# Joining the second attention's output projection and the router into one pipelined stage, and changing the operands of the weight unpacking

### What does this kernel compute?

```
w_gu   = unpack_fp4(gate_up_packed) * gate_up_scales        # and the same for down
...
o      = attention(layernorm(x))                            # heads, divided by their softmax sums
x      = x + layernorm(o @ Wo + bo)                         # the merge
flat   = layernorm(x)
logits = flat @ Wr + router_bias                            # 64 experts
out    = x + layernorm(shared_experts(flat) + routed_experts(flat, logits))
```

### What does the change do?

Unpacking: the scales are first copied to float32 times a constant on ScalarE, and the VectorE instruction with two operands and a scalar becomes a product of two tensors, float16 magnitudes times float32 scales.

`merge_heads` (its second use) and `route` become `merge_route`, one stage of ten unrolled rounds. In round i the projection works on chunk i, the normalisation for the router on chunk i-1, transposes and logits on chunk i-2. On TensorE a tile's 12 matmuls and a group of 8 transposes take turns. The normalised tokens are written by ScalarE (before: VectorE). The logits of a chunk's four tiles lie in one PSUM bank and are read by one VectorE instruction (before: four). The tokens are loaded from x2 chunk by chunk, so X isn't held in SBUF during the attention; x3 is stored and not loaded by this stage. The multiplications, splits and sums are otherwise those of before.

```diff
     units = [("gate_up", i) for i in range(QUARTERS)] + [("main", i) for i in range(NB)] + [("rest", 0)]
     with ExitStack() as ctx:
         a = Phase(nc, ctx, tag)
         mag = a.sb("mag", [P, 2, MOST // 2], I32)
         sign = a.sb("sign", [P, MOST // 2], I32)
         wf = a.sb("wf", [P, 2, MOST], F32)
+        scaled = [a.sb(f"scaled{i}", shape, F32) for i, shape in enumerate(([P, 2 * INTER], [P, NB, D], [P, NR, D]))]
+        s_sc = a.sem("scales")
...
-                    nc.vector.scalar_tensor_tensor(of(unit, wf[:, n % 2, :]), vals, FS * 2.0 ** 14, scale_of(unit),
-                                                   ALU.mult, ALU.mult).then_inc(s_wf, 1)
+                    dve.wait_ge(s_sc, {"gate_up": 1, "main": 2, "rest": 3}[kind])
+                    nc.vector.tensor_tensor(of(unit, wf[:, n % 2, :]), vals, scale_of(unit), ALU.mult).then_inc(s_wf, 1)
...
             def _(act):
+                act.wait_ge(*loaded)
+                nc.scalar.activation(scaled[0][:, :], scales[0][:, :], ACT.Copy, scale=FS * 2.0 ** 14).then_inc(s_sc, 1)
+                for i in range(1, 3):
+                    nc.scalar.activation(scaled[i][:, :, :], scales[i][:, :, :], ACT.Copy, scale=FS * 2.0 ** 14
+                                         ).then_inc(s_sc, 1)
...
-
-
+def merge_route(nc, tag, ident16, eps_col, OT, SM, RS, w_out, b_out, w_r, b_r, X2, shared, WE, lg, X3, XN, XT):
...
+                def heads_in(c):
+                    after(sp, s_lo, (c - 1) * KD)
+                    if c * CH >= LAST:
+                        sp.wait_ge(s_rd, 16)
...
+                def tokens_in(c):
+                    after(sp, s_xf, (c - 1) * TPC)
+                    after(sp, s_x3[c % 2], 16 * (c // 2))
+                    sp.dma_start(xr[:, c % 2, :, :], X2[:, c * TPC:(c + 1) * TPC, :]).then_inc(s_xr[c % 2], 16)
+
+                def rows_in(c):
+                    after(sp, s_wl, 3 * c)
+                    for i in range(3):
+                        sp.dma_start(stage[:, i, :], shared[i][:, c, :]).then_inc(s_st[i], 16)
...
+                for i in range(NCH + 2):
+                    if valid(i + 2):
+                        heads_in(i + 2)
+                    c = i - 2
+                    if valid(c):
+                        sp.wait_ge(s_xT, (c + 1) * BANKS)
+                        sp.dma_start(XT[:, c, :], xT[:, c % 2, :, :, :].rearrange("p a k n -> p (a k n)")
+                                     ).then_inc(s_xt[c % 2], 16)
+                    if valid(i):
+                        sp.wait_ge(s_X, (i + 1) * TPC)
+                        sp.dma_start(X3[:, i * TPC:(i + 1) * TPC, :], xr[:, i % 2, :, :]).then_inc(s_x3[i % 2], 16)
+                    c = i - 1
+                    if valid(c):
+                        sp.wait_ge(s_lo2, (c + 1) * TPC)
+                        sp.dma_start(XN[c * CH:(c + 1) * CH, :].rearrange("(t p) w -> p t w", p=P),
+                                     xn[:, c % 2, :, :, :].rearrange("p t a d -> p t (a d)")).then_inc(s_xn[c % 2], 16)
+                    if valid(i + 1):
+                        rows_in(i + 1)
+                        tokens_in(i + 1)
...
+                def turn(c, b):
+                    if b == 0:
+                        pe.wait_ge(s_lo2, (c + 1) * TPC)
+                    after(pe, s_xT, c * BANKS + b - 1)
...
+                def logits(c, t):
+                    if t == 0:
+                        pe.wait_ge(s_wlo, KD + 1)
+                        pe.wait_ge(s_xT, (c + 1) * BANKS)
+                        after(pe, s_lg, c - 1)
+                    for j, (wp, xp, k) in enumerate(mms):
+                        last = nc.tensor.matmul(pL[:, c % 2, t * E:(t + 1) * E], xT[:, c % 2, xp, k, t * P:(t + 1) * P],
+                                                Wr[wp][:, k, :], start=(j == 0), stop=(j == len(mms) - 1))
+                    last.then_inc(s_L, 1)
...
+                pe.wait_ge(s_wlo, KD)
+                for i in range(NCH + 2):
+                    for t in range(TPC):
+                        if valid(i):
+                            product(i, t)
+                        if valid(i - 2):
+                            turn(i - 2, t)
+                    if valid(i - 2):
+                        for t in range(TPC):
+                            logits(i - 2, t)
...
+                def shifted(c):
+                    act.wait_ge(s_var, c + 1)
+                    nc.scalar.activation(sd[:, :], vb[:, :], ACT.Sqrt, bias=eps_col[:, 0:1]).then_inc(s_sd, 1)
+                    act.wait_ge(s_rs, 2 * (c + 1))
+                    for t in range(TPC):
+                        nc.scalar.activation(y[:, c % 2, t, :], y[:, c % 2, t, :], ACT.Identity, bias=off[:, t:t + 1],
+                                             scale=rs[:, t:t + 1]).then_inc(s_z, 1)
+
+                def normal(c):
+                    act.wait_ge(s_var2, c + 1)
+                    nc.scalar.activation(sd2[:, :], vb2[:, :], ACT.Sqrt, bias=eps_col[:, 0:1]).then_inc(s_sd2, 1)
+                    act.wait_ge(s_rs2, 2 * (c + 1))
+                    after(act, s_lo2, c * TPC)
+                    after(act, s_xn[c % 2], 16 * (c // 2))
+                    after(act, s_pT, (c - 1) * BANKS)
+                    for k in range(TPC):
+                        nc.scalar.activation(xf[:, k, :], xr[:, c % 2, k, :], ACT.Identity, bias=off2[:, k:k + 1],
+                                             scale=rs2[:, k:k + 1]).then_inc(s_xf, 1)
+                        if k >= 1:
+                            normal_high(c, k - 1)
+                    normal_high(c, TPC - 1)
+
...
+                for i in range(NCH + 2):
+                    for k in range(KD):
+                        if valid(i + 1):
+                            high(i + 1, k)
+                        if valid(i - 2):
+                            turned(i - 2, k)
+                    if valid(i):
+                        rows_high(i)
+                        shifted(i)
+                    if valid(i - 1):
+                        normal(i - 1)
...
+                for i in range(NCH + 2):
+                    for t in range(TPC):
+                        if valid(i + 1):
+                            scaled(i + 1, t)
+                        if valid(i):
+                            last = projected(i, t)
+                    if valid(i):
+                        variance(last, st, tmp, vb, s_var)
+                    if valid(i - 1):
+                        dve.wait_ge(s_X, i * TPC)
+                        for k in range(TPC):
+                            last = steps.did(nc.vector.bn_stats(st2[:, k, :], xr[:, (i - 1) % 2, k, :]))
+                    if valid(i):
+                        scale(i, s_z, s_sd, sd, rs, tmp, off, s_rs)
+                    if valid(i - 1):
+                        variance(last, st2, tmp2, vb2, s_var2)
+                    if valid(i):
+                        for j in range(3):
+                            dve.wait_ge(s_wh, 3 * i + j + 1)
+                            nc.vector.scalar_tensor_tensor(WE[j][1][:, i, :], stage[:, j, :], WS, WE[j][0][:, i, :],
+                                                           ALU.mult, ALU.subtract).then_inc(s_wl, 1)
+                    if valid(i - 1):
+                        scale(i - 1, s_xf, s_sd2, sd2, rs2, tmp2, off2, s_rs2)
+                    c = i - 2
+                    if valid(c):
+                        dve.wait_ge(s_L, (c + 1) * TPC)
+                        nc.vector.scalar_tensor_tensor(lg[:, c * TPC:(c + 1) * TPC, :],
+                                                       pL[:, c % 2, 0:TPC * E].rearrange("p (t e) -> p t e", e=E), 1.0 / WS,
+                                                       br[:, :].unsqueeze(1).to_broadcast([P, TPC, E]), ALU.mult, ALU.add
+                                                       ).then_inc(s_lg, 1)
...
+                low(0)
+                for i in range(NCH + 2):
+                    if valid(i + 1):
+                        low(i + 1)
+                    if valid(i):
+                        pool.wait_ge(s_xr[i % 2], 16 * (i // 2 + 1))
+                        for t in range(TPC):
+                            pool.wait_ge(s_z, i * TPC + t + 1)
+                            nc.gpsimd.tensor_tensor(xr[:, i % 2, t, :], xr[:, i % 2, t, :], y[:, i % 2, t, :], ALU.add
+                                                    ).then_inc(s_X, 1)
+                    c = i - 1
+                    if valid(c):
...
+                            pool.wait_ge(s_hi2, c * TPC + k + 1)
+                            nc.gpsimd.tensor_tensor(xn[:, c % 2, k, 1, :], xf[:, k, :], xn[:, c % 2, k, 0, :],
+                                                    ALU.subtract).then_inc(s_lo2, 1)
...
         with ExitStack() as tokens:
             X = tokens.enter_context(nc.sbuf_tensor("X", [P, NT, D], F32))
             loaded = load_tokens(nc, "x2_in", X, X2)
-            QK1 = dram("qk1", [2, 2 * D, N], F16)
```

(230 more changed lines are left out.)

79 lines of the change are left out of this document (10 added, 69 removed).

### What did one profiled run look like?

How to read it: one execution, slowest core, us unless ns; L and a number is a source line. 1 busy time by engine, 2 the same in 40 slices (tenths; PEclk the granted TensorE clock), 3 DMA queues, 4 the chain that set the end, 5 groups by cost and what they waited for, 6 DMA issues and landing times. The chain is left out here.

```text
span 3497.3 us, 54544 instructions
## 1 busy us (share of the span) xinstructions
PE 2845.7 (81%) x16808; PEld 1315.9 (38%) x16808; DVE 2074.3 (59%) x4159; ACT 1417.7 (41%) x2046; POOL 883.8 (25%) x1083
## 2 busy tenths in 40 slices
PE   6688888550999999579979999998643699999888
PEld 3233333110444444234423333332223345666333
DVE  5688888388333333143336666664556577776786
ACT  3266666422223222133325555555324313765232
POOL 0012112144122223133321111111543101222762
PEclk9799999775999999789979999999875799999999
DMA  4311111460000000312233222222646403987542
GB/s 141 92 40 46 41 47 44 99 151 0 1 24 12 12 12 24 127 58 108 100 95 75 64 69 70 71 68 54 171 143 227 161 37 135 315 308 278 194 155 97
DMA packets 236809, 346.74 MB, mean 99 GB/s; under 512 B 97575, under 2 KB 132007, under 8 KB 228112
## 3 DMA queue, kind: packets, MB, share of 16 engines
q1 hardware_dynamic: 220320, 307.60, 28.6%
q0 software_dynamic: 15360, 30.26, 2.9%
q10 hardware_dynamic: 1008, 7.34, 0.5%
HBM read 242.78 MB, written 122.16 MB: 104 GB/s over the span
## 5 line engine op out<-in xcount | busy, mean ns | idle before, releaser
L792 DVE TENSOR_REDUCE b_mx<-b_pS 128x1 f32<-128x512 f32 (+3 forms) x1536 | 787.9, 553 | 271.3 <-PE b_pS L675 205.5
L757 ACT ACTIVATE b_pt<-b_pA 128x1024 bf16<-128x1024 f32 (+7 forms) x768 | 580.3, 808 | 523.7 <-PE b_pA L697 517.5
L675 PE MATMUL b_pS<-b_ks,b_qs 96*128 96x512 bf16 (+7 forms) x1536 | 488.7, 341 | 107.2 <-DVE b_mx L792 64.1
L654 POOL TENSOR_SCALAR_AFFINE_SELECT b_pt<-b_pt 128x256 bf16<-128x256 bf16 (+1 forms) x512 | 202.2, 407 | 961.7 <-ACT b_pt L757 961.6
L711 PE MATMUL b_pO<-b_pt,b_vt 128*33 128x512 f32 (+7 forms) x2304 | 383.3, 440 | 0.2
L697 PE MATMUL b_pA<-b_qs,b_ks 97*128 97x512 f16 (+7 forms) x1536 | 371.9, 328 | 3.6 <-ACT b_pt L757 3.5
L1948 PE MATMUL m_pG<-m_xT,we 128*128 128x512 f16 x1536 | 345.4, 382 | 6.8 <-DMA m_xT<-xnt 6.8
L1408 PE MATMUL d_pG<-d_xT,d_Wg 128*128 128x512 bf16 x1408 | 316.8, 388 | 15.0 <-DVE d_hf L1287 14.1
L675 PEld LDWEIGHTS b_pS<-b_ks,b_qs 96*128 96x128 bf16 (+1 forms) x1536 | 148.4, 97 | 454.2 <-DVE b_mx L792 338.9
L444 PE MATMUL a_pQ<-a_xT,a_W 128*128 128x512 f16 (+1 forms) x1024 | 228.8, 384 | 2.4 <-DVE a_xT L305 1.7
L679 PE MATMUL b_pS<-identb,mask_qk 128*128 128x128 bf16 x1024 | 230.1, 225 | 0.0
(11 more groups left out here) (262 smaller groups left out, 3778.9 us busy)
## 6 DMA issues: line engine op xcount, KB each, us to landing
qk<-a_qk SPq DMA_DIRECT2D x24, 1024.0 KB
b_qs<-qk SPq DMA_DIRECT2D x128, 128.0 KB, 2.7
b_ks<-qk SPq DMA_DIRECT2D x128, 128.0 KB, 2.8
ot<-b_ot SPq DMA_DIRECT2D x128, 128.0 KB
c_at<-ot SPq DMA_DIRECT2D x64, 256.0 KB, 4.9
c_rb<-rs SPq DMA_DIRECT2D x64, 256.0 KB, 7.1
m_ws<-in_L_ffn_Wg SPq DMA_DIRECT2D x64, 256.0 KB
m_ws<-in_L_ffn_Wu SPq DMA_DIRECT2D x64, 256.0 KB
```

What stands on the lines that cost most here:

```text
L654: nc.gpsimd.affine_select(out=diag, in_=diag, compare_op=ALU.is_ge, fill=0.0, base=0, pattern=[[0, 2], [1, P]], channel_multiplier=-1).the ...
L675: last = nc.tensor.matmul(pS[:, slot, 0:w], qs[u][0:KR, a, i * P:(i + 1) * P], ks[u][0:KR, a, half * CH:half * CH + w], start=True, stop=n ...
L757: nc.scalar.activation(pt[:, n % RINGP, :, 0:w], pA[:, n % 2, :, 0:w], ACT.Exp, scale=scale).then_inc(s_exp, 1)
L792: nc.vector.tensor_reduce(mx[:, half, a, i:i + 1], pS[:, (u * USES + idx) % 2, 0:w], AX.X, ALU.max).then_inc(s_mx, 1)
```

### What were the times without the change?

| | |
|---|---|
| median of 3 runs | 3495.14 us (3491.59 to 3500.09) |
| profiled execution: time / span | 3499.03 / 3497.3 us |
| granted TensorE clock, mean over the span | 0.912 |
| busy: PE, DVE, ACT, POOL | 2845.7, 2074.3, 1417.7, 883.8 us |
| DVE L1172, scaling in `unpack` | 43.2 us in 7 instructions |
| PE L961, matmuls of both merges | 115.3 us for hi in 384 (first and second), idle before them 134.8 us |

### What was expected?

It took hand-offs between engines, no engine being full, to bound the rounds: 30 + 19 + 24 + 6 x 32.5 + 36 = 304 us, 14 less than 318, so 3481 us, between 3458 and 3506.

### Faster or slower?

Faster: a run takes 1.0% less time than it did.

The changed kernel takes 3458.82 us (median of 4 runs, 3454.73 to 3464.13) against 3496.01 us (4 runs, 3491.59 to 3500.09): a ratio of 0.9895, 95% interval 0.9876 to 0.9913, or 37 us less (30 to 43). The profiled execution took 3464.13 us, with a span of 3462.4 us.

A forecast was written before the change was run, and what follows sets the result against it.

The forecast's parts named there:

- The break goes: Between merge and router's stage: the 26 us across the barrier vanish, less two rounds of filling.
- A loop of waits sets the full round: Joined stage: VectorE's last scale, ScalarE, four GpSimd subtractions, transposes between products, VectorE again; about 32.5 us a round.
- the full round: Joined stage: 7 us wait, three times transposes and product, some 13 us of VectorE; 32.5 against 32.8 a chunk before.
- The sum of 304 us: Attention's end to mixture: 30 + 19 + 24 + 6 x 32.5 + 36 = 304 us, 14 less than 318.
- The start: From the attention's end until the first matmul: 30 us, as in the kernel before.
- VectorE's tail: End of each full round: VectorE's statistics, scales and weight splits, some 13 us.
- Draining: End of the joined stage, last stores included: 36 us.
- rounds 0 and 1: The joined stage's first two rounds, which fill it: 19 and 24 us.
- Unpacking gives nothing: Unpacking's 8.28 us scaling stays held by GpSimd's subtraction; nothing counted, one chance in seven of gaining 15 to 25 us.
- The clock as the way to a loss: TensorE idles some 10 us a round, clock falls to 0.5, later products take twice as long; kernel 3508 us; slower 0.20.
- Rounds of 37 us: Full rounds in the slow-clock case: they make 331 us for the stretch and 3508 us for the kernel.

### Why was the prediction right in direction and too small?

The main cause: the projection's rounds and the router's rounds now overlap. So projection work fills the break of 26 us between the stages, and each of the two parts works, on another chunk, while the other one waits. Together with an earlier start it shortens the way from the attention to the mixture from 318.9 to 287.7 us, 31 of the 37 us by which the medians differ. By the stage's windows the break (26 us) is gone, the start is 4 us shorter, and the rounds, filling and draining included, take 260.4 us, against 128 + 134 = 262 for the two stages before: the shorter full rounds pay for filling and draining, and little more. When the overlap was taken out of the changed kernel, so that the tokens had to be loaded again for the second half, it took 3502.6 us, more than the kernel before: the break was back with 28 us, the projections' pass was 10 us longer than before, and the way from the first transposes to the mixture 14 us, most of it by the normalisation on ScalarE (1.8 us a chunk).

- **The break goes: right.** The prediction took 26 us away and paid two rounds of filling for them. With the two passes one after the other and the break only filled by loading and normalising chunk 0 ahead, 24 us net vanished up to the first transposes (33 us of idle time, less 9 us by which the products before them took longer); 11.6 came back behind them, and the kernel took 3476.0 us. So about half of the stage's gain, 17 of 31 us with the earlier start, can be had without overlapped rounds. How the other 14 us split between a smoother passage and shorter rounds isn't settled by these runs.
- **A loop of waits sets the full round: right.** The prediction named the loop of VectorE's last scale, ScalarE, four GpSimd subtractions, transposes, products, VectorE again. In the changed kernel TensorE waited 12.8 us in each round and VectorE 11 us. With the transposes put behind the four products, and ScalarE's order to match, the round went from 30.65 to 23.5 us, and the kernel to 3416.2 us.
- **The sum of 304 us: the step that failed, by its sizes; the stage took 286.1.** The prediction charged the rounds with filling and draining 274 us, 12 more than both stages had taken; they took 260.4. The start, taken over as 30 us, took 25.7. In detail: the full round was put at 7 us to the transposes, 12 us for three transposes and products, and some 13 us of VectorE's work behind, 32.5 with rounding up. The round shown in the trace has 7.1, 11.9 and 11.5 us, and the mean of six is 30.65: together they are 11.1 us shorter than forecast. It is VectorE's tail that was over-sized: its statistics, scales and splits follow one another without idle time, and the square root on ScalarE costs it nothing, since it falls beside the second set of statistics. The start is shorter because the new stage asks for the heads ahead of the softmax sums and the bias. With the old order alone put back the first matmul stood at 31.0 instead of 27.3 us after the attention's last copy. Draining was put at 36 us and took 32.0; rounds 0 and 1 at 43 and took 44.5. Of 18 us missed, 11 are the full rounds, 4 the start and 4 the drain, less 1.5 for rounds 0 and 1.
- **Unpacking gives nothing: right.** VectorE's product of float16 and float32 lasts 8.28 us and ends 2.96 us after GpSimd's subtraction, like the old form; without GpSimd beside it either lasts 3.09 us. With the old unpacking alone put back the ratio to the kernel before was the same 0.9895, and unpacking took 77.8 us in both.
  The Trainium skill, page "SBUF — State Buffer", section "Who interferes with whom", says that a VectorE instruction with two SBUF inputs contends with a GpSimd instruction that reads SBUF, and that the later one is blocked until the other ends. The 8.28 us agree; the rule names no width of an operand, and both forms were held alike.
- **The clock as the way to a loss: it acted, but cost little.** After the wait of 12.8 us the first four matmuls took 1.91 us, four later ones 1.03. From the first transposes to VectorE's read of that product it is 5.8 us, and 3.0 for each of the two after it: some 3 us a round. The granted clock was 0.51 in the first 5.3 us after that wait (1.2 GHz) and 1.00 in the 6 us of products behind them (2.4 GHz). Rounds of 37 us, as the prediction feared, would have needed the later products to run slowly too.

The medians differ by 6 us more than the stage. In the profiled pair 3.5 us lie before the stage, where the first attention's merge, whose code is unchanged, waited 34.6 us before its first matmul in one profile and 30.7 in the other; over all seven profiles this wait varies between these two. The rest isn't traced to a place.

### What carries over to other kernels?

When two stages over the same chunks are joined, cost the round as a closed loop: from an engine's last instruction of one round over every hand-off to that engine's next. The length of that loop, not the work, is the period; an engine's queue order decides it, so put what waits for the previous round behind what doesn't wait (here 7 us a round and 43 us in all, more than the 37 of the whole change). And look at what a break between stages is made of: here 28 of TensorE's 36 idle us came back with no barrier there, as the last chunk's chain and a reload, because the code was joined and the data not overlapped.

### What did the runs show of the hardware?

- Even a tiny VectorE instruction with two SBUF operands took longer while GpSimd worked: the 128x4 product for the offset takes 0.16 us by itself and 1.02 us in each full round, when GpSimd is adding beside it; that is on the loop. The Trainium skill's rule above (page "SBUF — State Buffer", section "Who interferes with whom") covers it, since both inputs lie in SBUF.
- Moving the normalisation from VectorE to ScalarE is no gain by itself: where the rounds don't overlap and ScalarE also copies the transposes, a chunk took 18.26 us instead of 16.46.
